# Another order for a kernel's first loads and last matrix products, with a PSUM bank for the last step

## The chip, the cores and the metric

One core of a Trainium2 chip. The time is device time of one execution, in microseconds (us). TensorE multiplies matrices, ScalarE (ACT in the profile), VectorE (DVE) and GpSimd (POOL) do the elementwise work, and SyncE (SP) issues transfers. Transfers of ScalarE and SyncE go through queues of their own (q10 and q1 in the profile), those of GpSimd through q0; 16 DMA engines serve them all.

## What is computed

Four layers run over x, 128 sequences of 64 steps with 256 numbers each, and each adds its result to x: a gated recurrence conditioned on a vector per sequence (`cond`), a layer of 16 experts chosen by token number, and two more recurrences. Cut to what matters here:

```python
# layer 0: gates from x, from the state h and from the conditioning vector
vz, vr, vh = video @ C_z + b_z, video @ C_r + b_r, video @ C + b
z = sigmoid(x_t @ W_z + h @ U_z + vz)
r = sigmoid(x_t @ W_r + h @ U_r + vr)
h = (1 - z) * h + z * tanh(x_t @ W + r * h @ U + vh)
# layer 1: experts; the token number (ids) gives the expert and the slot of each row
# layer 2
gate = sigmoid(h @ Wh.T + z_t @ Wz.T + b);  h = tanh(h * (1 - alpha) + gate * z_t)
# layer 3
h = tanh(h @ Wh + x_t @ Wx + b)
# each layer: x = x + its h of all steps
```

## The kernel before

Everything is held with features on the partitions: `xs` keeps x for all 64 steps as 256 numbers per partition and step, with `cond` in front of step 0. Two steps make a pair; there are NP = 32 pairs. The kernel has three phases: layer 0 step by step (with the routing of the token numbers beside it), the experts, and then layers 2 and 3 together, layer 3 running one to two pairs behind layer 2.

Each engine has its own program, in the order in which it is written; semaphores join them. Products with a state are full float32 (`prod32`, 8 matmuls, recorded at line 450). Products with an input are done for a whole pair in three passes over a high and a low part (`prod_split`, 12 matmuls, line 471): ScalarE copies the high part (for weights at line 760, for x at line 772), VectorE subtracts it for the low part (line 1161).

The head. SyncE issues the first loads from line 331 on, ScalarE those at lines 749 (`cond`) and 751 (the three conditioning matrices `wc`, in the order z, h, r). TensorE warms up on zeros, waits for `cond` and the first `wc`, and does 24 matmuls with `wc`, 8 per gate; ScalarE adds the biases from `vec` (line 897) after the high part of the same gate's weights. Then TensorE does the 36 matmuls of the first pair with the split weights `wr_g` (`project_x`), again in the order z, h, r. VectorE's order at the head is: low part of x, low part of z, four operations on `id_i` (lines 1115 to 1118), one on `vec`, low part of h, the one-hot of the experts (line 1122), low part of r.

The tail. In `last_pair`, called with t = 62, `step2` is the state product of layer 2 (two per pair, banks `G`), `step3` that of layer 3 (banks `Q`), `proj3` the product of layer 3 with a pair of inputs, and `single3` the same product for one step, in float32. `step3(62)` adds to what `single3(62)` left in half a bank, `step3(63)` to the other half. ScalarE's `state3` (line 1041) makes state t of layer 3 from `step3(t)`, `gate2` (line 1029) and `state2` (line 1035) belong to layer 2, and VectorE adds the state of layer 2 to x (line 1491), which is the input of `single3`. The result leaves in two ways: SyncE stores x after layer 2, and GpSimd's `add_h3` adds the states of layer 3 of a pair to it with an accumulating transfer (line 1643). For the last such pair, steps 60 and 61, it waits for state 61. Steps 62 and 63 are added by VectorE (line 1559) and stored by SyncE (line 429). Then SyncE waits for all stores, and each engine ends with a drain (line 83). The banks `REC` (4 and 5) hold the receptance products of layer 1 until pair 31 and are not used in the last pairs.

Of the kernel before, what the change touches and what calls it, by code (L numbers as in the profile page):

```python
# [36 lines left out]
ACT = mybir.ActivationFunctionType  # L37
# [3 lines left out]
B, T, D = 128, 64, 256  # L41
K = D // P
W = K * B
# [10 lines left out]
U_R, U_Z, U_H, L2_H, L3_H = range(5)  # L54
# [13 lines left out]
Q = P // 4  # L68


def wait_past(eng, sem, count):

    if not isinstance(count, int) or count > 0:
        eng.wait_ge(sem, count)
# [7 lines left out]
def build(nc, x, cond, ids, cmats, mats, smats, vecs, w_key, w_value, out, turned, rows, yrows):  # L82
    with ExitStack() as ctx:
        scope = [ctx]

        def sb(name, shape, dt=F32):
            return scope[0].enter_context(nc.sbuf_tensor(name, shape, dt))

        def sem(name):
            return ctx.enter_context(nc.semaphore(name))  # L90
# [3 lines left out]
        def pair_of(bk):  # L94
            return bk[:, :].rearrange("p (o s b) -> p o s b", o=K, s=2)


        xs = sb("xs", [P, (T + 1) * W])
        wm = sb("wm", [P, 5, K, D])
# [22 lines left out]
        with ExitStack() as phase:  # L122
# [11 lines left out]
            id_i = sb("id_i", [P, T], I32)  # L134
# [32 lines left out]
        with ExitStack() as phase:  # L167
# [9 lines left out]
            h3 = sb("h3", [P, 4, W])  # L177
# [7 lines left out]
        c_in, vec_in, id_in = sem("c_in"), sem("vec_in"), sem("id_in")  # L185
# [77 lines left out]
        def pair(n, before=0):  # L263

            return bass.ds(n * 2 * W + (1 - before) * W, 2 * W)

        def half(k):
            return slice(k * B, (k + 1) * B)

        def split_of(tile):  # L270

            return lambda c, k: tile[:, c, :, k, :]
# [3 lines left out]
        wx = wm[:, U_R, :, :]  # L276
# [51 lines left out]

        @block.sync
        def _(sp):  # L330
            sp.dma_start(xs[:, pair(0)], x[:, 0:2 * W]).then_inc(x0_in, 16)
            sp.dma_start(wsrc[:, S_Z, :, :], smats[:, S_Z, :, :]).then_inc(ws_in[S_Z], 16)
            sp.dma_start(id_i[:, :], ids).then_inc(id_in, 16)
            sp.dma_start(vec[:, :, :], vecs).then_inc(vec_in, 16)
            sp.dma_start(wsrc[:, S_H, :, :], smats[:, S_H, :, :]).then_inc(ws_in[S_H], 16)
            sp.dma_start(wsrc[:, S_R, :, :], smats[:, S_R, :, :]).then_inc(ws_in[S_R], 16)
            sp.dma_start(xs[:, pair(1)], x[:, 2 * W:4 * W]).then_inc(x1_in, 16)
            sp.dma_start(wm[:, U_R:U_H + 1, :, :], mats[:, U_R:U_H + 1, :, :]).then_inc(um_in, 16)
# [99 lines left out]
        def _(pe):  # L438
# [3 lines left out]
            def prod32(dst, w, rhs, start=False, ready=None):  # L442

                for k in range(K):
                    if ready:
                        pe.wait_ge(ready[0], ready[1] + k + 1)
                    for o in range(K):
                        mm = pe.matmul(dst(o), w[:, k, o * P:(o + 1) * P], rhs(k),  # L450
                                       start=start and o == 0 and k == 0, stop=k == K - 1, skip_group_check=True)
                return mm
# [13 lines left out]
            def prod_split(bk, m, rhs, first=0, last=6 * K, seeds=False):  # L466


                passes = [(o, k, a, b) for o in range(K) for k in range(K) for a, b in ((HI, HI), (HI, LO), (LO, HI))]
                for o, k, a, b in passes[first:last]:  # L470
                    mm = pe.matmul(pair_of(bk)[:, o, :, :], wr_of(m)[:, m % 3, a, k, o * P:(o + 1) * P], rhs(b, k),  # L471
                                   start=not seeds and (o, k, a, b) == (0, 0, HI, HI), stop=False, skip_group_check=True)
                return mm

            def step_of(bk, s):
                return lambda o: pair_of(bk)[:, o, s, :]
# [10 lines left out]
            for g in ORDER:  # L487
                for part in range(2):
                    pe.matmul(gates[g][0][:, part * D:(part + 1) * D], zeros_r[:, 0:P], zeros_r[:, :],
                              start=part == 0, stop=True, skip_group_check=True)  # L490
# [142 lines left out]
            G, Q, REC, Y = bank[0:2], bank[2:4], bank[4:6], bank[6:8]  # L633
# [15 lines left out]
            def proj3(n, q):  # L649
                pe.wait_ge(x3_lo, n + 1)  # L650
                prod_split(Q[q], S_L3, split_of(x3s)).then_inc(x3_used, 1)

            def step3(t, q, s):
                pe.wait_ge(h3_ready, t + 1)
                prod32(step_of(Q[q], s), wm[:, L3_H, :, :], lambda k: h3[:, (2 * q + s - 1) % 4, half(k)])\
                    .then_inc(p3_mm, 1)

            def step2(t, q, s, banks=G):

                prod32(step_of(banks[q], s), wm[:, L2_H, :, :], lambda k: h2[:, 1 - s, half(k)],  # L660
                       ready=(h2_ready, 2 * t)).then_inc(g_mm, 1)
# [23 lines left out]
                    turn_y(2, 0, s, 2)  # L685
                proj2(1, 1)

            def single3(t, q, s):
                pe.wait_ge(x3_ready, t + 1)
                prod32(step_of(Q[q], s), wx, lambda k: xs[:, t * W + W + k * B:t * W + W + (k + 1) * B], start=s == 0)  # L690

            def last_pair(t, q):
                step2(t, q, 0)
                step3(t - 3, q, 1)
                proj3(NP - 2, 1 - q)
                step2(t + 1, q, 1)
                step3(t - 2, 1 - q, 0)
                pe.wait_ge(wx_in, 16)
                single3(t, q, 0)
                step3(t - 1, 1 - q, 1)  # L700
                single3(t + 1, q, 1)
                step3(t, q, 0)
                step3(t + 1, q, 1)

            def pair_c(n, q, i, ahead):
                if isinstance(n, int) and n >= NP - 1:
                    if n == NP - 1:
                        last_pair(2 * n, q)
                    return
# [33 lines left out]
        def _(act):  # L743
# [2 lines left out]

                act.wait_ge(zeros_set, 1)

            act.dma_start(xs[:, 0:W], cond).then_inc(c_in, 16)
            for m in ORDER:  # L750
                act.dma_start(wc[:, m, :, :], cmats[:, m, :, :]).then_inc(cm_in[m], 16)

# [248 lines left out]
            G, Q, REC = bank[0:2], bank[2:4], bank[4:6]  # L1001
# [18 lines left out]
            def high_x3(n):  # L1020
                own_wait()
                act.wait_ge(x3_ready, 2 * n + 2)
                wait_past(act, x3_used, n)
                act.activation(flat(x3s, HI), xs[:, pair(n)], ACT.Copy).then_inc(x3_hi, 1)

            def gate2(t, q, s, banks=G):
                act.wait_ge(g_mm, t + 1)
                for k in range(K):
                    act.activation(g2[:, half(k)], pair_of(banks[q])[:, k, s, :], ACT.Sigmoid,  # L1029
                                   bias=vec[:, V_B2, k:k + 1]).then_inc(g_sig, 1)  # L1030

            def state2(t, s):
                for k in range(K):
                    act.wait_ge(pre_ready, 2 * t + k + 1)
                    act.activation(h2[:, s, half(k)], pre[:, half(k)], ACT.Tanh).then_inc(h2_ready, 1)

            def state3(t, q, s, i):
                wait_past(act, summed[q], i * 16)
                act.wait_ge(p3_mm, t + 1)
                for k in range(K):  # L1040
                    a = act.activation(h3[:, 2 * q + s, half(k)], pair_of(Q[q])[:, k, s, :], ACT.Tanh,  # L1041
                                       bias=vec[:, V_B3, k:k + 1])
                a.then_inc(h3_ready, 1)

            def last_pair(n, q, i):
                t = 2 * n
                state3(t - 4, q, 0, i - 1)
                high_x3(n - 1)
                gate2(t, q, 0)
                state2(t, 0)  # L1050
                state3(t - 3, q, 1, i - 1)
                gate2(t + 1, q, 1)
                state3(t - 2, 1 - q, 0, i)
                state2(t + 1, 1)
                state3(t - 1, 1 - q, 1, i)
                state3(t, q, 0, i)
                state3(t + 1, q, 1, i)

            def pair_c(n, q, i, ahead):
                if isinstance(n, int) and n >= NP - 1:  # L1060
                    if n == NP - 1:
                        last_pair(n, q, i)
                    return
                if exists(n - 1):
                    high_x3(n - 1)
                if exists(n):
                    gate2(2 * n, q, 0)
                if exists(n - 2):
                    state3(2 * n - 4, q, 0, i - 1)
                if exists(n):  # L1070
                    state2(2 * n, 0)
                if ahead and exists(n + RA, start=RA):
                    high_xr(n + RA, 1 - parity(q), parity(q), 2)
                if exists(n - 2):
                    state3(2 * n - 3, q, 1, i - 1)
                if exists(n):
                    gate2(2 * n + 1, q, 1)
                if exists(n + 2):
                    high_x2(n + 2)
                if exists(n):  # L1080
                    state2(2 * n + 1, 1)
                if ahead and exists(n + RA, start=RA):
                    receptance(n + RA, REC[parity(q)])
# [624 lines left out]
```

## Time and profile before

| | us |
|---|---|
| median of 3 executions | 776.59 |
| lowest and highest | 776.4 and 779.82 |
| the profiled execution | 776.68 |
| its span, first to last instruction | 775.0 |

The profile is that of one execution. The span goes from the first to the last instruction, the time of the execution has a little around it (1.68 us). Rows of a timeline give the start and the duration in us, the engine, the line, the operation, what is written and read, how many instructions are merged, and in brackets the idle time before them with what ended it. An engine's name with a small q is its sequencer, which issues transfers and waits. Matmuls overlap: eight of them are recorded as 1.06 to 1.16 us, while the next eight start 0.9 us after them.

### The profile page before, as it was taken

The page shows a single profiled execution, that of the slowest core. Times are in us where ns is not written, and L with a number is a line of the kernel's source. Part 1 is how long each engine was busy: PE and PEld are TensorE (multiplying, and loading weights), DVE is VectorE, ACT ScalarE, POOL GpSimd, SP SyncE. Part 2 cuts the span into 40 slices and gives each one's busy share as a digit, 9 for nine tenths or more (in the row PEclk, how much of TensorE's full clock was granted, in tenths as well). Part 3 has the DMA queues.
Part 4 walks back from the last instruction along what each step waited for, and adds up shares of the span by engine and source line. Part 5 has one row for each costly group of instructions (what it writes and reads, how often), then busy time and mean ns, then how long its engine had stood idle before and what let it go on. Part 6 is the DMA issues. An engine that isn't in the chain of part 4 may idle for free.

```text
span 775.0 us, 18588 instructions
## 1 busy us (share of the span) xinstructions
PE 761.2 (98%) x6182; PEld 742.2 (96%) x6182; DVE 620.6 (80%) x1439; ACT 500.2 (65%) x1196; POOL 227.7 (29%) x233
## 2 busy tenths in 40 slices
PE   8999999999999999999999999999999999999996
PEld 8999999999999999989999999998999999999996
DVE  5788777777777777769899998888888887787773
ACT  7455655555555555667777777765666766667663
POOL 2112664333333333400000000025343343444411
PEclk9999999999999999999999999999999999999999
DMA  9956675463333333266665676323345454555544
GB/s 334 333 136 172 178 194 147 122 189 81 81 81 82 81 82 82 74 177 188 195 195 167 190 207 173 99 75 103 83 92 114 82 94 110 99 112 117 121 82 69
DMA packets 119059, 104.44 MB, mean 135 GB/s; under 512 B 72674, under 2 KB 97769, under 8 KB 118882
## 3 DMA queue, kind: packets, MB, share of 16 engines
q1 hardware_dynamic: 107826, 78.19, 35.2%
q0 software_dynamic: 10608, 24.77, 15.8%
q10 hardware_dynamic: 576, 0.92, 0.3%
q8 instruction: 19, 0.31, 0.2%
q14 instruction: 30, 0.25, 0.1%
HBM read 54.30 MB, written 49.68 MB: 134 GB/s over the span
## 4 chain that ended last, share of the span: by engine, by line
PE 93%; DVE 3%; DMA 2%; ACT 1%; issue 1%; ACTq 0%; DVEq 0%; POOLq 0%; SPq 0%
PE bank L450 36%; PE bank L471 32%; PE bank L609 12%; PE bank L595 11%; PE bank L641 2%; DMA wc<-cmats 1%; DMA ein<-rows 1%; DMA yrow<-yrows,slot_i 0%; DMA rows<-ein,slot_i 0%; DMA yrows<-yo 0%; DVE xs L1475 0%; DVE rr L1463 0%; DVE pos L1149 0%; DVE bank L1185 0%; ACT h L1041 0%
## 5 line engine op out<-in xcount | busy, mean ns | idle before, releaser
L450 PE MATMUL bank<-h,wm 128*128 128x128 f32 x2032 | 248.7, 275 | 1.0 <-ACT h L1041 0.8
L450 PEld LDWEIGHTS bank<-h,wm 128*128 128x128 f32 x2032 | 237.4, 192 | 1.9 <-ACT h L1041 1.0
L471 PE MATMUL bank<-xsp,wr_g 128*128 128x256 f32 x1152 | 166.2, 289 | 0.0
L471 PEld LDWEIGHTS bank<-xsp,wr_g 128*128 128x128 f32 x1152 | 144.1, 189 | 0.0
L1634 POOL DMA_INDIRECT yrow<-yrows,slot_i x64 | 72.1, 1127 | 212.0 <-DMA yrows<-yo 191.4
L1588 POOL TENSOR_TENSOR xs<-xs,h 128x256 f32<-128x256 f32 x63 | 45.5, 723 | 184.9 <-DVE h L1334 176.9
L609 PEld LDWEIGHTS bank<-wvr,hidr 128*128 128x128 f32 x768 | 94.3, 192 | 1.2
L609 PE MATMUL bank<-wvr,hidr 128*128 128x256 f32 x768 | 94.6, 283 | 0.0
L595 PE MATMUL bank<-einr,wkr 128*128 128x512 f32 x384 | 90.1, 390 | 0.0
L595 PEld LDWEIGHTS bank<-einr,wkr 128*128 128x128 f32 x384 | 71.1, 188 | 14.1
L1597 POOL DMA_INDIRECT rows<-ein,slot_i x64 | 75.8, 1184 | 14.3 <-issue 11.5
L871 ACT ACTIVATE rg<-bank 128x256 f32<-128x256 f32 x63 | 24.1, 383 | 77.7 <-PE bank L450 77.4
L450 PE MATMUL bank<-rg,wm 128*128 128x128 f32 x504 | 66.8, 275 | 0.8 <-DVE rg L1317 0.7
L1643 POOL DMA_DIRECT2D out<-h x31 | 30.1, 972 | 127.6 <-ACT h L1041 115.4
L1481 DVE TENSOR_TENSOR gz<-g,xs 128x128 f32<-128x128 f32 x128 | 33.9, 290 | 36.6 <-ACT g L1029 36.5
L450 PEld LDWEIGHTS bank<-rg,wm 128*128 128x128 f32 x504 | 61.5, 191 | 1.3 <-DVE rg L1317 1.2
L1395 DVE TENSOR_TENSOR hsq<-hrel 128x512 f32<-128x512 f32 x64 | 44.2, 691 | 16.5 <-ACT hrel L958 13.1
L471 PE MATMUL bank<-x2s,wr 128*128 128x256 f32 x384 | 53.1, 287 | 0.7 <-DVE x2s L1161 0.7
L958 ACT ACTIVATE hrel<-bank 128x512 f32<-128x512 f32 x64 | 38.3, 599 | 22.9 <-PE bank L595 22.9
L471 PE MATMUL bank<-x3s,wr 128*128 128x256 f32 x384 | 53.0, 286 | 0.1
L1029 ACT ACTIVATE g<-bank,vec 128x128 f32<-128x128 f32 x128 | 40.0, 363 | 19.8 <-PE bank L450 18.5
L1041 ACT ACTIVATE h<-bank,vec 128x128 f32<-128x128 f32 x128 | 40.0, 367 | 19.0 <-PE bank L450 19.0
(155 smaller groups left out, 1243.4 us busy)
## 6 DMA issues: line engine op xcount, KB each, us to landing
rows<-zeros SPq DMA_DIRECT2D x4, 2048.0 KB
wkv<-w_key SPq DMA_DIRECT2D x16, 512.0 KB, 4.3
wkv<-w_value SPq DMA_DIRECT2D x16, 512.0 KB, 5.0
out<-xs SPq DMA_DIRECT2D x31, 256.0 KB, 3.2
out<-h POOLq DMA_DIRECT2D x31, 256.0 KB, 4.2
turned<-quad SPq DMA_DIRECT2D x244, 32.0 KB, 1.8
ein<-turned SPq DMA_DIRECT2D x61, 128.0 KB, 2.1
ein<-rows SPq DMA_DIRECT2D x60, 128.0 KB, 2.9
```

Source lines behind the costliest of these rows:

```text
L450: mm = pe.matmul(dst(o), w[:, k, o * P:(o + 1) * P], rhs(k), start=start and o == 0 and k == 0, stop=k == K - 1, skip_group_check=True)
L471: mm = pe.matmul(pair_of(bk)[:, o, :, :], wr_of(m)[:, m % 3, a, k, o * P:(o + 1) * P], rhs(b, k), start=not seeds and (o, k, a, b) == (0, ...
L595: mm = pe.matmul(HB[f % 2][:, :], wkr[:, u, a, k, f * P:(f + 1) * P], einr[:, b, k, :], start=k == 0 and (a, b) == (HI, HI), stop=k == K - ...
L609: mm = pe.matmul(OB[2 * u + s // 2][:, (s % 2) * D:(s % 2 + 1) * D], hidr[:, a, f, s * P:(s + 1) * P], wvr[:, u, b, f, :], start=f == 0 an ...
L958: act.activation(hrel[:, f % 2, :], HB[f % 2][:, :], ACT.Relu).then_inc(rel_ready, 1)
L1029: act.activation(g2[:, half(k)], pair_of(banks[q])[:, k, s, :], ACT.Sigmoid, bias=vec[:, V_B2, k:k + 1]).then_inc(g_sig, 1)
L1041: a = act.activation(h3[:, 2 * q + s, half(k)], pair_of(Q[q])[:, k, s, :], ACT.Tanh, bias=vec[:, V_B3, k:k + 1])
L1395: dve.tensor_tensor(hsq[:, f % 2, :], hrel[:, f % 2, :], hrel[:, f % 2, :], ALU.mult)\
L1481: dve.tensor_tensor(gz[:, half(k)], g2[:, half(k)], xs[:, bass.ds(t * W + W + k * B, B)], ALU.mult)\
L1588: pool.tensor_tensor(xs[:, at(t)], xs[:, at(t)], h[:, 1 - u, :], ALU.add).then_inc(x1_ready, 1)
L1597: pool.indirect_dma_start(rows, bass.IndirectOffsetOnAxis(slot_i[:, t:t + 1], axis=0), row[:, u, :], None, bounds_check=last_slot, oob_is_ ...
L1634: pool.indirect_dma_start(yrow[:, u, :], None, yrows, bass.IndirectOffsetOnAxis(slot_i[:, t:t + 1], axis=0), bounds_check=zero_row, oob_is ...
```

## The change

At the head, the load of `cond` is issued by SyncE as its first transfer and no longer by ScalarE; and the load of the token numbers, `id_i`, stands behind the weights of gate h instead of ahead of `vec`. At the tail, in the last pair, TensorE does step 60 of layer 3 ahead of step 63 of layer 2 and step 61 ahead of the single product of step 62; the single product of step 63 comes behind step 62 and, with step 63, goes to a bank of its own, `REC[1]`, with a start flag of its own. ScalarE's order in the last pair is changed in the same way: state 60 ahead of the gate of step 63, state 61 ahead of the last state of layer 2.

```diff
         def _(sp):
+            sp.dma_start(xs[:, 0:W], cond).then_inc(c_in, 16)
             sp.dma_start(xs[:, pair(0)], x[:, 0:2 * W]).then_inc(x0_in, 16)
             sp.dma_start(wsrc[:, S_Z, :, :], smats[:, S_Z, :, :]).then_inc(ws_in[S_Z], 16)
-            sp.dma_start(id_i[:, :], ids).then_inc(id_in, 16)
             sp.dma_start(vec[:, :, :], vecs).then_inc(vec_in, 16)
             sp.dma_start(wsrc[:, S_H, :, :], smats[:, S_H, :, :]).then_inc(ws_in[S_H], 16)
+            sp.dma_start(id_i[:, :], ids).then_inc(id_in, 16)
             sp.dma_start(wsrc[:, S_R, :, :], smats[:, S_R, :, :]).then_inc(ws_in[S_R], 16)
...
-            def step3(t, q, s):
+            def step3(t, q, s, banks=Q):
                 pe.wait_ge(h3_ready, t + 1)
-                prod32(step_of(Q[q], s), wm[:, L3_H, :, :], lambda k: h3[:, (2 * q + s - 1) % 4, half(k)])\
+                prod32(step_of(banks[q], s), wm[:, L3_H, :, :], lambda k: h3[:, (2 * q + s - 1) % 4, half(k)])\
                     .then_inc(p3_mm, 1)
...
-            def single3(t, q, s):
+            def single3(t, q, s, banks=Q):
                 pe.wait_ge(x3_ready, t + 1)
-                prod32(step_of(Q[q], s), wx, lambda k: xs[:, t * W + W + k * B:t * W + W + (k + 1) * B], start=s == 0)
+                prod32(step_of(banks[q], s), wx, lambda k: xs[:, t * W + W + k * B:t * W + W + (k + 1) * B], start=True)
 
             def last_pair(t, q):
                 step2(t, q, 0)
                 step3(t - 3, q, 1)
                 proj3(NP - 2, 1 - q)
+                step3(t - 2, 1 - q, 0)
                 step2(t + 1, q, 1)
-                step3(t - 2, 1 - q, 0)
+                step3(t - 1, 1 - q, 1)
                 pe.wait_ge(wx_in, 16)
                 single3(t, q, 0)
-                step3(t - 1, 1 - q, 1)
-                single3(t + 1, q, 1)
                 step3(t, q, 0)
-                step3(t + 1, q, 1)
+                single3(t + 1, q, 1, REC)
+                step3(t + 1, q, 1, REC)
...
-            act.dma_start(xs[:, 0:W], cond).then_inc(c_in, 16)
             for m in ORDER:
                 act.dma_start(wc[:, m, :, :], cmats[:, m, :, :]).then_inc(cm_in[m], 16)
...
                 state2(t, 0)
                 state3(t - 3, q, 1, i - 1)
+                state3(t - 2, 1 - q, 0, i)
                 gate2(t + 1, q, 1)
-                state3(t - 2, 1 - q, 0, i)
+                state3(t - 1, 1 - q, 1, i)
                 state2(t + 1, 1)
-                state3(t - 1, 1 - q, 1, i)
                 state3(t, q, 0, i)
-                state3(t + 1, q, 1, i)
+                state3(t + 1, q, 1, i, REC)
```

## Rows read from the trace of the kernel before

**Rows 1.** The page, chain that ended last, share of the span by engine

```profile
PE 93%; DVE 3%; DMA 2%; ACT 1%; issue 1%; ACTq 0%; DVEq 0%; POOLq 0%; SPq 0%
```

**Rows 2.** The same chain in order of time, head: start us, us, what

```profile
1.28 4.70 DMA wc<-cmats
...
6.11 2.92 PE bank L450 x24
9.03 4.24 PE bank L471 x36
...
17.40 0.40 ACT hh L871
```

**Rows 3.** Timeline, issues of the first loads on either queue

```profile
0.82 0.42 ACTq L749 DMA_DIRECT2D xs<-cond  x1
0.83 0.39 SPq L331 DMA_DIRECT2D xs<-x  x1
...
1.28 1.41 ACTq L751 DMA_DIRECT2D wc<-cmats  x3
1.28 0.42 SPq L332 DMA_DIRECT2D wsrc<-smats  x1
```

**Rows 4.** Loads issued before 1.7 us, then to 3.2: KB, median us to landing

```profile
xs<-x SPq DMA_DIRECT2D x1, 256.0 KB, 3.7
wc<-cmats ACTq DMA_DIRECT2D x1, 256.0 KB, 4.7
wsrc<-smats SPq DMA_DIRECT2D x1, 256.0 KB, 4.4
xs<-cond ACTq DMA_DIRECT2D x1, 128.0 KB, 3.9
...
wc<-cmats ACTq DMA_DIRECT2D x3, 256.0 KB, 5.0
wsrc<-smats SPq DMA_DIRECT2D x1, 256.0 KB, 5.4
id_i<-ids SPq DMA_DIRECT2D x1, 32.0 KB, 4.4
```

**Rows 5.** Queues from 5 to 6 us: packets, MB, share of 16 DMA engines

```profile
q10 hardware_dynamic: 186, 0.34, 90.1%
```

**Rows 6.** Timeline of ScalarE and VectorE, the split weights of the first pair

```profile
5.66 0.63 ACT L760 ACTIVATE wr_g<-wsrc 128x512 fp32r<-128x512 f32 x1 [0.42 <-DMA wsrc<-smats]
...
6.33 0.69 DVE L1161 TENSOR_TENSOR wr_g<-wsrc,wr_g 128x512 fp32r<-128x512 f32 x1 [0.36 <-ACT wr_g L760]
...
8.81 0.69 DVE L1161 TENSOR_TENSOR wr_g<-wsrc,wr_g 128x512 fp32r<-128x512 f32 x1 [0.80 <-ACT wr_g L760]
...
10.67 0.69 DVE L1161 TENSOR_TENSOR wr_g<-wsrc,wr_g 128x512 fp32r<-128x512 f32 x1
```

**Rows 7.** Timelines of the tail: TensorE, then ScalarE, VectorE and GpSimd

```profile
761.54 1.95 PE L450 MATMUL bank<-h,wm 128*128 128x128 f32 x16
763.33 1.06 PE L450 MATMUL bank<-xs,wm 128*128 128x128 f32 x8
764.26 1.16 PE L450 MATMUL bank<-h,wm 128*128 128x128 f32 x8
...
766.20 1.16 PE L450 MATMUL bank<-h,wm 128*128 128x128 f32 x8
...
761.15 0.61 ACT L1041 ACTIVATE h<-bank,vec 128x128 f32<-128x128 f32 x2
...
764.10 0.51 ACT L1035 ACTIVATE h<-pre 128x128 f32<-128x128 f32 x2
764.64 0.42 DVE L1491 TENSOR_TENSOR xs<-xs,h 128x256 f32<-128x256 f32 x1 [0.53 <-ACT h L1035]
...
766.44 0.86 POOL L1643 DMA_DIRECT2D out<-h  x1 [3.52 <-ACT h L1041]
```

**Rows 8.** End of the kernel, line 83: ns min/median/max, first and last start us

```profile
L83 POOLq DRAIN  x1: 8301/8301/8301, 766.4 to 766.4; - x1
...
L83 SPq DRAIN  x1: 7/7/7, 772.5 to 772.5; - x1
```

More of the change, by code:

```diff
@@ L1035, in state2, with state3 @@
                     act.activation(h2[:, s, half(k)], pre[:, half(k)], ACT.Tanh).then_inc(h2_ready, 1)
-            def state3(t, q, s, i):
+            def state3(t, q, s, i, banks=Q):
                 wait_past(act, summed[q], i * 16)
@@ L1040, in state3 @@
                 for k in range(K):
-                    a = act.activation(h3[:, 2 * q + s, half(k)], pair_of(Q[q])[:, k, s, :], ACT.Tanh,
+                    a = act.activation(h3[:, 2 * q + s, half(k)], pair_of(banks[q])[:, k, s, :], ACT.Tanh,
                                        bias=vec[:, V_B3, k:k + 1])
```

## The prediction

> **What bounds the kernel now.** I read the page first: the chain that ended last lies on TensorE for 93% of the span [rows 1]. So only a change that moves the head of that chain, its few breaks, or what stands behind its end can move the time. The diff touches nothing in the loops between, so two places count, and I read them separately.
>
> The head. The chain in order of time [rows 2] opens with the load of `wc` on ScalarE's queue; the first product starts at 6.11 us when it has landed, then come 24 products with `wc` (2.92 us) and 36 with `wr_g` (4.24 us, 0.118 each), without a break. At 17.40 the chain goes over to ScalarE and VectorE, so whatever the head gains or loses up to there is handed on.
>
> The tail. The chain of waits stops at the last add, but the span does not. The end-of-kernel rows [rows 3] show GpSimd's queue in one drain of 8.3 us from 766.4, so until 774.7, while SyncE's queue, which waits for the last store, reaches its own drain at 772.5. The span is 775.0. So the last event that decides the end is GpSimd's last accumulating store, issued at 766.44 [rows 4], which `add_h3` holds until state 61 of the last recurrence is there, and not the products and stores of states 62 and 63, which come after it. What comes after state 61 has 2.2 us of room (774.7 less 772.5).
>
> **The head, part by part.** Two edits: the load of `cond` goes from first place on ScalarE's queue to first place on SyncE's, and `id_i` falls from third to sixth place there. Nothing is added; only the order changes.
>
> Issue slots. One issue takes some 0.47 us (three of `wc` in 1.41) [rows 5]. So the three `wc` loads are issued 0.46 us earlier (at 0.82, not 1.28), the first `x` load and the first `wsrc` load (gate z) one slot later, `vec` and the second `wsrc` (gate h) keep their slot, `id_i` moves from slot three to slot six, 1.4 us later, and the third `wsrc`, the next `x` loads, `wm` and the zero fill behind them are issued one slot later. The last group costs nothing as long as it stands in line behind the same bytes.
>
> Bytes. With issue plus time to landing [rows 5, 6], the loads land in pairs, one from either queue: `x` (256 KB) at 4.5 beside `cond` (128) at 4.7, `wsrc` z (256) at 5.7 beside the first `wc` (256) at 6.0. Then SyncE's queue has only `id_i` (32 KB) and `vec` (128 rows of 16 numbers, so 8 KB), in small pieces, and ScalarE's queue takes 90% of the DMA engines' time between 5 and 6 us [rows 7], so the second and third `wc` are there at 6.7 and 7.5. In KB brought in: 384 at 4.7, 896 at 6.0, 1184 at 6.7, 1448 at 7.5, and 1704 with `wsrc` h at 8.1.
> In the new order the pairs are `cond` and the first `wc` (384 KB, so at 4.7), `x` and the second `wc` (896, at 6.0), `wsrc` z and the third `wc` (1408, so at 7.4), then `vec`, `wsrc` h (still 8.1) and `id_i` (about 8.2). In either pair before, SyncE's load came 0.2 to 0.3 ahead of its partner, so I take `wsrc` z at 7.2, against 5.7: 1.5 us later. The small loads that let ScalarE's queue run ahead now stand behind it.
>
> What the gain is: `wc` at 4.7, 6.0 and 7.4 lets the 24 products end at about 8.4 instead of 9.03. What it runs into: the 36 products need the split of `wsrc`, made by ScalarE and VectorE [rows 8]. ScalarE makes the high part of z at 5.66, VectorE the low part at 6.33, then the routing of `id_i` (from about 7.0), the low part of h at 8.81 after 0.80 us of waiting, the one-hot, and the low part of r at 10.67, done at 11.36. The third dozen of products starts at 9.03 + 24 x 0.118 = 11.86. So a late `wsrc` z has 0.80 + 0.50 = 1.3 us of room, and 1.5 us uses it up: the third dozen starts 0.2 us later than now, though the first starts earlier. `id_i` at 8.2 is just ahead of its use (7.0 + 1.5 = 8.5) and adds nothing. What is queued behind on VectorE, the one-hot and the first states, shifts by the same 0.2 us.
> Sum for the head: +0.2 us. Its bounds: -0.4 (only the issue slots move, below), and +0.8 (`wsrc` z with its partner at 7.5 gives +0.5; `id_i` at 8.8, 0.3 us after its use, gives the rest).
>
> The Trainium skill, page "DMA: Bandwidth & Descriptors", section "Issuing engines are not separate DMA queues", says that DMAs from different engines interleave on the same 16 DMA engines, and that spreading them saves only the issue time. By that rule taken alone the head gains one slot, the first rival below; the pairs in the rows speak for the interleaving, while the 90% says that what stands opposite in the other queue decides as well.
>
> **The tail, part by part.** On TensorE now: the products of `x3s` end at 761.54, step 63 of the gated recurrence (`step2`) and step 60 of the last one (`step3`) follow as 16 products until 763.33, so step 60 starts at 761.54 + 8 x 0.112 = 762.43; step 61 starts at 764.26 and step 62 at 766.20 [rows 4]. From step to step that is 1.94 us: 0.9 of products, then drain, two activations and the handover. TensorE's other work, 0.9 us a time, lies in the 1.04 us between. So the recurrence is bound by its own links from step 60 on.
> The change puts step 60 ahead of step 63 of the other. It then needs only state 59, which ScalarE makes from 761.15 for 0.61 us [rows 4], so it starts at 761.8 and not 762.43; step 61 at 761.8 + 1.94 = 763.75, 0.5 earlier than 764.26. The 8 products put off fill the gap between step 60 and step 61 (0.9 in 1.04), and ScalarE's order is changed with them: state 60 until 763.7 (0.6 us, just ahead of step 61), the gate of step 63 as long again from 763.9 on, when its products are through, and state 61 from 765.0 to 765.65. No clash. So state 61, GpSimd's last store and, if its drain is as long as now, the end of the span come 0.5 us earlier. Bounds: 0 (the drain ends by something else than its start) to -0.6 (the whole 762.43 less 761.8).
> The third piece, the bank of its own in `REC` with the start flag, lets the single product of step 63 come behind step 62, in TensorE's last gap instead of ahead of step 62. Its input is then ready at 765.65 + 0.51 + 0.42 = 766.6, as the other recurrence's last state (L1035) and the add behind it (L1491) [rows 4] now stand behind state 61 on ScalarE; the gap opens at 766.6 too (765.7 + 0.9). If that is late, only step 63 and the last store are late, and these have the 2.2 us of room. So I cost the bank at nothing, either way; its cover is the drain, and if that went, the last add would still be 0.5 earlier.
>
> **How the numbers follow.** Head +0.2, tail -0.5: -0.3 us. The profiled execution took 776.68 us (span 775.0), 0.09 above the median of 776.59; so 776.3. Its own range, 775.9 to 776.8.
> - Forecast, 776.3: chance 0.5.
> - Rival: the head gains. Only the issue slots move, `wsrc` z comes 0.46 later and stays inside its 1.3 us of room, and the 24 products start 0.4 earlier. For it: each queue issues in slots of 0.47; against it: the pairs and the 90%. -0.4 - 0.5: 775.7. Chance 0.2.
> - Rival: the end does not follow. GpSimd's drain is one row, and nothing in the trace shows what ends it; if it is not its last issue, head +0.2, tail 0: 776.8, a hair slower. The change then would not do at the end what it does on TensorE. Chance 0.15.
> - Rival, slower: VectorE becomes the bound of the head. `wsrc` z at 7.5 and `id_i` at 8.8 put the low part of r 0.8 us later. It decides from the point at which the two take more than 1.3 us of room plus the 0.5 that the tail gives. If GpSimd's drain stands still as well, 777.4; with the tail, 776.9. Chance 0.1.
> - The rest, 0.05: something in neither place.
>
> All of these lie within 0.5% of the time before (3.9 us), about what a measurement of this kernel can tell from no change. The three runs shown reach from 776.4 to 779.82, so one of them alone is 0.4% off. For the range I take 775.3 (the gaining rival and 0.4 below it) to 777.7 (the slow rival and 0.3 above). Faster by over 0.5%: 0.02; slower: 0.04, for a cost that no row shows; within: 0.94.
>
> **What would show it right or wrong.** In the profile after: the first product with `wc` at 4.8 to 5.0 with short breaks before the second and third eight; the split of z on ScalarE at 7.2 and not 5.66; VectorE without its 0.80 us wait, or waiting for `id_i`; the third dozen of the 36 starting at about 12.1. If the split of z comes at about 6.1, the gaining rival holds. At the end: 8 products of step 60 right behind those of `x3s` with about 0.3 us of waiting, step 61 half a microsecond ahead, and GpSimd's drain again some 8.3 us from its last store. A drain that is longer by 0.5 us makes the third case. The forecast as a whole would be wrong if the time moved by over 1 us either way, since no row of these two places holds that much.

## The result, and the profile after

(A reading aid: in the prediction the group numbers from 3 on are shifted against the list of rows. Its rows 3 are Rows 8, its rows 4 are Rows 7, and its rows 5, 6, 7 and 8 are Rows 3, 4, 5 and 6. From here on the numbers are those of the list.)

| | median us | lowest to highest | executions |
|---|---|---|---|
| before | 778.37 | 776.27 to 779.99 | 21 |
| after | 777.09 | 776.06 to 778.56 | 21 |

The ratio is 0.9984, with a 95% interval of 0.9976 to 0.9992: 1.3 us less, between 0.6 and 1.9. The forecast was 776.3 us and a difference of -0.3 us. The time lies in the forecast range and within 0.5% of before; the interval of the difference leaves out -0.3. Two things in the table are worth more than the median. The fastest executions of the two kernels are 0.2 us apart, and before spreads over 3.7 us: 6 of its 21 executions lie at 776.3 to 776.6, 8 at 777.7 to 778.8 and 7 at 779.5 to 780.0. Of after, 14 of 21 lie between 776.88 and 777.62. The change took away long executions rather than time from a short one.

The profiled execution of after took 776.96 us; that of before, 776.68, lies with its shortest six. So the two profiles show after as slower. First the page of after, its span and the shares of the chain that ended last:

```profile
span 775.2 us, 18588 instructions
...
PE 92%; DVE 3%; DMA 2%; ACT 1%; issue 1%; SPq 0%; ACTq 0%; DVEq 0%; POOLq 0%
```

TensorE still carries the chain, as in [rows 1]. Now the loads of after that were issued from 1.7 to 3.2 us (KB, median us to landing):

```profile
wc<-cmats ACTq DMA_DIRECT2D x2, 256.0 KB, 5.1
wsrc<-smats SPq DMA_DIRECT2D x2, 256.0 KB, 5.8
id_i<-ids SPq DMA_DIRECT2D x1, 32.0 KB, 5.4
vec<-vecs SPq DMA_DIRECT2D x1, 8.0 KB, 5.7
```

The timeline of TensorE in the head of after (start us, us, instruction):

```profile
4.43 4.52 PE L451 MATMUL bank<-xs,wc 128*128 128x128 f32 x24
...
9.08 3.20 PE L472 MATMUL bank<-xsp,wr_g 128*128 128x256 f32 x24
...
12.47 1.63 PE L472 MATMUL bank<-xsp,wr_g 128*128 128x256 f32 x12 [0.18 <-DVE wr_g L1161]
```

And the timelines of ScalarE and VectorE beside it:

```profile
7.61 0.63 ACT L760 ACTIVATE wr_g<-wsrc 128x512 fp32r<-128x512 f32 x1 [1.71 <-DMA wsrc<-smats]
...
8.27 0.69 DVE L1161 TENSOR_TENSOR wr_g<-wsrc,wr_g 128x512 fp32r<-128x512 f32 x1 [1.64 <-ACT wr_g L760]
...
8.88 0.19 DVE L1115 TENSOR_SCALAR id_i<-id_i 128x64 int32<-128x64 int32 x1
...
11.72 0.69 DVE L1161 TENSOR_TENSOR wr_g<-wsrc,wr_g 128x512 fp32r<-128x512 f32 x1
```

Beside [rows 2, 6]: the products with `wc` start 1.68 us earlier (4.43, not 6.11) but take 4.52 us for 24 and not 2.92. The split of z starts at 7.61, not 5.66, and the last split at 11.72, not 10.67. It holds the third dozen of products until 12.47; in before these came without a break, at 11.70:

```profile
11.70 1.57 PE L471 MATMUL bank<-xsp,wr_g 128*128 128x256 f32 x12
```

The chain in order of time of after says the same. It opens with another load than in [rows 2], and the handover to ScalarE comes at 18.23, not 17.40:

```profile
1.74 5.84 DMA wsrc<-smats
...
12.47 1.63 PE bank L472 x12
...
18.23 0.40 ACT hh L871
```

The tail, TensorE in after, and then GpSimd:

```profile
761.02 1.68 PE L472 MATMUL bank<-x3s,wr 128*128 128x256 f32 x12
762.80 3.09 PE L451 MATMUL bank<-h,wm 128*128 128x128 f32 x24
765.73 1.06 PE L451 MATMUL bank<-xs,wm 128*128 128x128 f32 x8
766.67 1.16 PE L451 MATMUL bank<-h,wm 128*128 128x128 f32 x8
767.66 1.06 PE L451 MATMUL bank<-xs,wm 128*128 128x128 f32 x8
...
766.91 0.86 POOL L1643 DMA_DIRECT2D out<-h  x1 [3.00 <-ACT h L1041]
```

and the end of the kernel in after (ns, first and last start us), to set beside [rows 8]:

```profile
L83 POOLq DRAIN  x1: 8110/8110/8110, 766.9 to 766.9; - x1
...
L83 SPq DRAIN  x1: 7/7/7, 772.9 to 772.9; - x1
```

The products of `x3s` start 1.00 us later than in before (this row of before stands just ahead of the first of [rows 7]):

```profile
760.02 1.68 PE L471 MATMUL bank<-x3s,wr 128*128 128x256 f32 x12
```

GpSimd's last store comes only 0.47 us later (766.91, not 766.44), so the new tail gains 0.53 us from the `x3s` products on; its idle time ahead, 3.00 us against 3.52 in [rows 7], is the same 0.5. Head plus 1.0, tail less 0.5, and a last drain that is 0.19 us shorter (8.11, not 8.30): that makes the profile of after 0.28 us longer. It can't make the median 1.3 us shorter. The profiles hold the forecast's two terms; the executions hold something else.

### The profile page after: what moved, and what is told of

It is laid out like the page before. It is cut to its first block, busy times and chain, and to the rows that moved or that the text cites. A ratio compares the mean times of both kernels' runs of the same rounds, so it can differ in the third digit from the quotient of the medians.

```text
span 775.2 us, 18588 instructions
## 1 busy us (share of the span) xinstructions
PE 763.2 (98%) x6182; PEld 743.8 (96%) x6182; DVE 620.7 (80%) x1439; ACT 500.0 (64%) x1196; POOL 227.7 (29%) x233
## 4 chain that ended last, share of the span: by engine, by line
PE 92%; DVE 3%; DMA 2%; ACT 1%; issue 1%; SPq 0%; ACTq 0%; DVEq 0%; POOLq 0%
PE bank L451 36%; PE bank L472 31%; PE bank L610 12%; PE bank L596 11%; PE bank L642 2%; DMA wsrc<-smats 1%; DMA ein<-rows 1%; DMA yrow<-yrows,slot_i 0%; DMA rows<-ein,slot_i 0%; DMA yrows<-yo 0%; DVE xs L1475 0%; DVE wr_g L1161 0%; DVE rr L1463 0%; DVE pos L1149 0%; DVE bank L1185 0%
```

## The experiments

The theory formed from the two profiles: TensorE runs the head at either of its two clocks, 1.2 or 2.4 GHz, and the moment at which it rises differs from execution to execution. Before leaves TensorE idle for 1.48 us ahead of the `wc` products and then runs work that everything waits for (its row of the timeline is below); after has no gap there and runs this work while it must wait for `wsrc` z anyway. The rival: the load order gains in itself. All ratios are to before on the same chip, whose median was 778.8 us beside each group of kernels. They come from all executions, and so differ a little from the ratio of two medians.

```profile
6.11 2.92 PE L450 MATMUL bank<-xs,wc 128*128 128x128 f32 x24 [1.48 <-DMA wc<-cmats]
```

**The two parts alone, and the clock in the old head.** The head alone is before with

```
+ sp.dma_start(xs[:, 0:W], cond)        # first on SyncE
- sp.dma_start(id_i[:, :], ids)         # third; now behind wsrc S_H
- act.dma_start(xs[:, 0:W], cond)
```

> Only the head of the change: cond first on SyncE's queue, id_i behind the weights of gate h; the tail is that of the kernel before. Theory clock: TensorE's clock rises from 1.2 to 2.4 GHz at a moment that differs between executions; in the kernel before the critical products with wc run from 6.11 us on and lose time wherever the rise comes later than that, while in the new order the head waits for the weights of gate z until 9.1 us anyway, so a late rise costs nothing. Then the median is 0.5 to 1.2 us below the kernel before beside it (whose median was 778.4), though the profile's head is 0.8 us longer than the shown profile of before, and the times lie closer together. Rival tail: the gain of the whole change is the tail's alone, and the head costs its 0.8 us: 0.6 to 1.0 us above the kernel before.

Measured: 776.83 us, 0.9983 (0.9972 to 0.9995). Of 12 executions 8 lie at 776.4 to 777.3 and 4 at 778.7 to 779.3. The median is 2.0 us below before, more than expected, and the spread is hardly less: 3.0 us, against 3.4 beside it.

The tail alone is after with these three lines put back.

> Only the tail of the change: step 60 and 61 ahead, the last single product behind step 62 with a bank of its own; the head is that of the kernel before. Theory clock: 0.5 us below the kernel before, with the same wide spread of some 3.5 us, and where its profiled execution is a slow one the first record of the full clock lies after 6.1 us and the 24 products with wc take over 2.92 us. Rival tail: 1.2 us or more below the kernel before.

Measured: 778.47 us, 0.9998 (0.9987 to 1.0009); one execution at 775.88, the other 11 at 778.0 to 779.1. So the gain of the median comes with the head; whether the tail's 0.5 us is in this number can't be told, the interval reaching from 1.0 us less to 0.7 more. The profile is of a long execution (span 777.4). TensorE's timeline in its head, which is that of before:

```profile
6.04 4.26 PE L450 MATMUL bank<-xs,wc 128*128 128x128 f32 x24 [1.41 <-DMA wc<-cmats]
10.05 4.49 PE L471 MATMUL bank<-xsp,wr_g 128*128 128x256 f32 x36
```

The same 24 products that took 2.92 us in [rows 2] take 4.26 here. Windows of the same profile (us, busy time and instructions of PE, PEld, DVE, ACT and POOL, granted clock, DMA share, GB/s):

```profile
7.00:8.00 1.00, 1.00 (x7) 1.00 (x6) 0.82 (x5) 0.00 (x0) 0.00 (x0) 1.00 1.03 389
9.00:10.00 1.00, 1.00 (x11) 1.00 (x10) 0.43 (x1) 1.00 (x3) 0.00 (x0) 1.00 0.96 399
330.50:333.00 2.50, 0.63 (x6) 0.57 (x6) 0.00 (x0) 0.60 (x1) 0.00 (x0) 1.00 0.90 326
333.00:336.50 3.50, 3.50 (x18) 3.48 (x17) 1.29 (x2) 1.25 (x3) 0.00 (x0) 0.52 0.47 103
336.50:340.00 3.50, 3.50 (x17) 2.83 (x16) 1.91 (x3) 2.73 (x5) 0.00 (x0) 0.99 1.09 286
```

Between 7 and 8 us TensorE touches 7 products, between 9 and 10 it touches 11, both times busy throughout. The trace records the rise to 2.4 GHz at 8.86 us; the column shows 1.00 before that only because no record of the clock lies earlier. And there is a second place, which the theory had not named: after an idle stretch ahead of the experts, where TensorE waits for `ein` (busy 0.63 of 2.50 us), the granted clock is 0.52 for 3.5 us, so 1.2 GHz. Against the profile of before this head costs 18.67 - 17.40 = 1.27 us at the handover, and the `x3s` products start 3.04 later, so the second place costs some 1.8.

Two more kernels change the clock in the old head and nothing else: one has three more warming steps in the gap (their products aren't used), one is without the four warming steps that all others begin with.

```
+ keep_warm(3, zeros)                   # just before pe.wait_ge(c_in, 16)
```

> The kernel before with keep_warm(3) more between the priming products and the wait for cond, 6 recorded products that fill most of TensorE's idle time from 4.64 to 6.11. They write a bank that is started anew afterwards. Theory clock: the rise comes sooner or as soon, so the median falls by 0.5 to 2 us towards 776.5 and the spread shrinks. Rival tail (or: the clock doesn't matter): no change within 0.3 us.

Measured: 776.94 us, 0.9985 (0.9971 to 0.9998), 9 of 12 at 776.2 to 777.3, the other three at 778.8, 779.0 and 780.8: the median fell as expected, the spread didn't shrink. TensorE's timeline:

```profile
4.43 1.48 PE L482 MATMUL bank<-zeros 128*128 128x128 f32 x6
6.16 3.22 PE L450 MATMUL bank<-xs,wc 128*128 128x128 f32 x24 [0.24 <-DMA wc<-cmats]
```

```
- keep_warm(4, zeros)
```

> The kernel before without its keep_warm(4) at the start, so that TensorE does only the six priming products before it waits for cond. Theory clock: the rise to the full clock comes later, well behind 6.11; the 24 products at half the clock take 5.1 instead of 2.9 us and more of the 36 are slow too, so the median is 1 to 4 us above the kernel before. Rival: no change within 0.3 us.

Measured: 780.3 us, 1.0021 (1.0009 to 1.0032). TensorE's timeline:

```profile
6.12 5.46 PE L450 MATMUL bank<-xs,wc 128*128 128x128 f32 x24 [2.67 <-DMA wc<-cmats]
```

All 24 at 0.228 us, against 0.122 in [rows 2]: every one at the lower clock. The old order with its gap filled gains what the new order gains (0.9985 and 0.9983). As far as these intervals tell, the order gains through the clock and not through earlier loads. With the gap filled only the head is mended, which leaves the long executions that both kernels still have.

**The second place.** After, and the head alone, each with

```
+ keep_warm(8, ident)                   # in turn_first, before pe.wait_ge(ein_in[0], 16)
```

> The changed kernel with eight keep_warm products (16 recorded) on TensorE just ahead of the wait for the first expert's rows, where it idles some 2.1 us from 329.9 to 332.0. Theory clock: in a part of the executions the granted clock falls to 1.2 GHz shortly after this idle stretch (in the profile of the tail-only kernel from 333.1 to 336.5) and costs some 1.7 us; with the idle time filled the executions at 778.1 to 778.6 go, and the median is 0.1 to 0.5 us below the 777.1 of the changed kernel with a highest time under 777.8. Rival: the high executions have another cause; then some of them stay and the median is the same.

> Only the head of the change, with the same filling ahead of the experts: differs from e5 in the tail alone, and runs beside it. If the span ends by GpSimd's drain, and this by its last store, e6 is 0.5 us above e5 (0.3 to 0.7). If the tail's half microsecond doesn't reach the end, the two are equal within 0.2.

Measured: 776.83 us (776.39 to 777.38), 0.9968 (0.9956 to 0.998); and 777.31 (776.64 to 778.08), 0.9978 (0.9969 to 0.9987). None of these 17 executions lies above 778.1; of the 33 of after and of the head alone without the added line, 7 do. The windows of the first, for the stretch in which the clock had dropped above:

```profile
330.00:332.40 2.40, 2.09 (x19) 1.89 (x17) 0.00 (x0) 0.60 (x1) 0.00 (x0) 1.00 0.99 344
332.40:335.00 2.60, 2.56 (x21) 2.56 (x22) 1.10 (x2) 1.09 (x2) 0.00 (x0) 1.00 0.25 81
```

The two kernels differ by the tail alone, and their medians by 0.48 us (their ranges overlap). From the last `x3s` products to GpSimd's last store it is 5.90 us in the first (761.42 to 767.32) and 6.42 in the second (760.94 to 767.36), 0.52 less with the new tail. Their rows for GpSimd's last store, first of after with the line added, then of the head alone with it:

```profile
767.32 0.87 POOL L1644 DMA_DIRECT2D out<-h  x1 [3.00 <-ACT h L1042]
```

```profile
767.36 0.86 POOL L1644 DMA_DIRECT2D out<-h  x1 [3.53 <-ACT h L1042]
```

The same for before with both gaps filled, the old order and the old tail:

> The kernel before with both warm-ups, ahead of its first products and ahead of the experts, and nothing of the change. Theory clock: the spread of the kernel before is that of the clock at these two places, so this lies at 776.3 to 777.2 with under 1.3 us between its lowest and highest, as low as the changed kernel. Rival: some executions at 778 and more stay.

Measured: 777.55 us (776.86 to 777.9), 0.9984 (0.9973 to 0.9994). The spread is gone as foreseen, 1.0 us where before beside it spreads over 3.8; the level is 0.35 above the expected one.

The mean granted clock of each execution helps to tell which of the two places made it long. (A low clock counts in it wherever it lies, also at the end; the time ahead of the first record counts as 1.00, so a late rise at the head doesn't show.) Of the 68 executions of before beside these kernels, 34 have a mean of 0.995 or 0.996, and they took 777.97 us or more; of the 29 executions of the three kernels with the second gap filled and the old end, none has less than 0.997. Another 17 of the 68 took 778.3 to 778.9 us at a mean of 0.999. That leaves at most 2.3 us of low clock in them (0.0015 of 777 us, twice, as the clock is halved), so not the 3.5 us of the second place. In the head alone and in before with its gap filled, all 9 executions at 0.999 lie below 777.0, and the 7 long ones that these two still have are at 0.995 to 0.997: the kind at 0.999 goes when the head is changed. It is some 2.0 us longer than the executions of before at 776.5 to 776.9, and no profile of one is on record; the late rise above cost 1.27, so the size of this part is not shown.

**What ends the kernel.** After with the `keep_warm(8, ident)` line, and with GpSimd's last store (steps 60 and 61) replaced by adds of VectorE and stores of SyncE, as steps 62 and 63 already have them (the lines that set it; indices and counts go with them):

```
- store_x3(NP - 2, 0, NP // 2 - 1)      # SyncE
- for t in range(T - 2, T):             # SyncE's stores, VectorE's adds
+ for t in range(T - 4, T):
- if exists(n - 2, end=NP - 1):         # GpSimd, add_h3
+ if exists(n - 2, end=NP - 2):
```

> e5 with one more edit: the states of steps 60 and 61 too are added by VectorE and stored by SyncE, and GpSimd's accumulating store for that pair is dropped, so that its last one is that of steps 58 and 59, issued some 4 us earlier. Theory drain: the span ends 4.06 us after GpSimd's last store has landed (the same in six profiles); with that gone the end is SyncE's wait for its own last store, 2.0 to 2.2 us sooner, and the kernel is 2.0 to 2.2 us below e5. Rival: the drain of GpSimd is a fixed tail of the program whatever it stored last; then no change within 0.3 us.

Measured: 774.59 us (774.46 to 774.85), 0.994 (0.9927 to 0.9954), 2.24 below the kernel that it was made from. Its end:

```profile
L83 POOLq DRAIN  x1: 8120/8120/8120, 762.5 to 762.5; - x1
...
L83 SPq DRAIN  x1: 7/7/7, 772.5 to 772.5; - x1
```

GpSimd's drain ends at 770.7 and no longer decides; SyncE's last wait does, and the span is 772.7.

**Trying for more at the head.** To that kernel: the low parts of gates h and r ahead of the routing on VectorE.

> e7 with one more edit at the head: VectorE makes the low parts of the weights z, h and r one after the other and only then routes the ids and makes the one-hot. Theory: in the changed kernel the head's chain goes through VectorE's order (third dozen of products waits until 12.47); without the 0.9 us of routing and the 1.2 us one-hot in it that dozen starts at about 11.9 to 12.1, limited by ScalarE and TensorE, so 0.4 to 0.7 us below e7. Rival: the head is bound by the clock or by the landing of the weights; then no change within 0.2 us.

Measured: 774.57 us, 0.9941 (0.9927 to 0.9954): no gain. The 36 products run without a break, and then wait for something else. TensorE's timeline, then VectorE's, of this kernel:

```profile
8.77 4.48 PE L471 MATMUL bank<-xsp,wr_g 128*128 128x256 f32 x36
13.74 0.46 PE L450 MATMUL bank<-h,wm 128*128 128x128 f32 x2 [0.49 <-DVE h L1310]
...
12.05 1.22 DVE L1122 TENSOR_TENSOR onehot<-eidx,ef 128x1024 f32<-128x1024 f32 x1
13.30 0.49 DVE L1310 TENSOR_TENSOR h<-zg,hh 128x128 f32<-128x128 f32 x2
```

The one-hot now lies just ahead of the first state, which comes at 13.30. So in the next kernel it goes behind that state as well (`route_ones()` in the first spare time of the recurrence):

> e8 with the one-hot moved behind the first state and the low part of the second pair of x on VectorE: in e8 the third dozen of products no longer waited (11.67, 12.01 in e7), but the first state stood behind the one-hot until 13.3 and the next products began 0.2 us later than in e7. With the one-hot behind it the state is there at 12.5 and these products follow at 13.0 to 13.2: 0.3 to 0.6 us below e7. Rival: the chain at 17.8 goes over to VectorE anyway, which then still has the one-hot's 1.2 us to do: no change within 0.2 us.

Measured: 774.51 us, 0.9945 (0.9926 to 0.9963): none again. VectorE's timeline:

```profile
11.84 0.49 DVE L1311 TENSOR_TENSOR h<-zg,hh 128x128 f32<-128x128 f32 x2 [0.22 <-ACT hh L871]
...
13.61 1.21 DVE L1122 TENSOR_TENSOR onehot<-eidx,ef 128x1024 f32<-128x1024 f32 x1
14.86 1.22 DVE L1131 TENSOR_TENSOR_SCAN count<-carry,onehot 128x512 f32<-128x512 f32 x1
16.12 0.49 DVE L1318 TENSOR_TENSOR rg<-rg,h 128x128 f32<-128x128 f32 x2
```

The first state is 1.46 us earlier, 0.52 of it because z came earlier (its split begins at 6.77, against 7.29), but one-hot and count are due by then and stand ahead of `rg` of the next step, at 16.12. VectorE has this work to do somewhere, and in both places tried it lands on the path.

**The order by itself, once the clock is mended.** The kernel without GpSimd's last store, with the old load order and `keep_warm(3, zeros)` in its gap:

> e7 with the load order of the kernel before (cond on ScalarE's queue, id_i third) and keep_warm(3) more ahead of the wait for cond: it compares the two load orders where neither is left with TensorE idle ahead of its first products. Theory clock: the new order's gain was the clock and no better order of the loads, so with the warm-up the old order, whose head is 0.3 to 0.8 us shorter in the profiles, is 0.1 to 0.8 us below e7 (774.6). Rival: the new order is better in itself; then this is 0.3 us or more above e7.

Measured: 774.11 us (773.78 to 775.15), 0.9939 (0.992 to 0.9957). And the same kernel with `cond` first on SyncE but `id_i` back in third place:

> e7 with id_i back in its third place, ahead of vec: of the head only the load of cond is moved. From the profile of the changed kernel id_i landed at 8.6 and was used at 8.9, behind the low part of z, so it held nobody up: no change against e7 within 0.2 us. Rival: id_i and vec, in small pieces, make room for the loads opposite, so their place decides when the weights of gate z land; with id_i behind them nothing changes for z either, but those of gate h come 0.1 us later.

Measured: 774.59 us (773.9 to 775.08), 0.9942 (0.9924 to 0.9961). The ranges overlap, with each other and with the 774.46 to 774.85 of the new order (measured on another chip, where before had the same median): between the three orders nothing is separated, and the old one is not behind. It has the lowest median of all here; like the others made from that kernel it is 0.6% below before.

## Why the prediction was right or wrong

**The head's chain: right place, wrong question.** The prediction costed the head in one execution. Set side by side, the profiles say what decides in either order. (Rise: first record of 2.4 GHz in the trace. z: landing of the first `wsrc`. Handover: start of `hh` on ScalarE in the chain.)

| kernel | order | rise us | 24 `wc` products us | z us | handover us |
|---|---|---|---|---|---|
| before | old | 5.35 | 2.92 | | 17.40 |
| before, gap filled | old | 6.80 | 3.22 | | 17.76 |
| before, both gaps filled | old | 7.10 | 3.41 | | 17.85 |
| tail alone | old | 8.86 | 4.26 | | 18.67 |
| before, none warm | old | 12.29 | 5.46 | | 20.32 |
| last pair on VectorE, gap filled | old | 6.34 | 16 in 2.13, 8 in 1.16 | | 17.93 |
| head alone | new | 5.15 | | 6.72 | 17.36 |
| last pair on VectorE | new | 4.77 | | 7.12 | 17.82 |
| `id_i` third | new | 5.54 | | 7.32 | 18.02 |
| after | new | 7.12 | | 7.58 | 18.23 |
| head, experts' gap filled | new | 7.38 | | 7.71 | 18.45 |
| after, experts' gap filled | new | 5.08 | | 7.89 | 18.58 |

The two kernels with another order on VectorE are left out. In the old order the handover goes up with the rise of the clock in five of the six kernels. The sixth, in the last row of the old order, has an early rise and a late handover: its last eight products waited for the third `wc`, which was there at 8.36 (7.54 in before). Its chain:

```profile
2.24 6.12 DMA wc<-cmats
...
8.40 1.16 PE bank L449 x8
```

So the landing of a load can move the old head too. In the new order the handover doesn't follow the rise (5.08 goes with the latest handover): it is the landing of z plus 10.64 to 10.74 us in all six. So the change swaps one variable for another. The old head is at its best where the clock rises early, as in the profile of before; where it rises late it loses time, 1.27 us in the tail alone. The new head waits for z between 6.7 and 7.9 and lets the clock rise meanwhile. That is the mechanism for which the prediction had no term, and the experiment that fills the old gap gives the same gain, within its interval, without any change of the order.

The Trainium skill, page "TensorE: Matmul & The Clock Gate", section "Part 1: The HAM clock gate (the "warmup" mystery)", says that how many products run at the low clock at the start differs from run to run of one kernel, and that the loss is under 1% of a usual span. The trace agrees: 5.35 and 8.86 us with the same head, and 1.27 us of 775.

**The head's term, +0.2: mis-sized in the profile.** The mechanism stood as written: `wsrc` z lands late, the room of 1.3 us is used up, and the third dozen waits for the low part of r. The profile shows 12.47 against the predicted 12.1, and +0.83 at the handover. The size that was off is the landing of z: it was put at 7.2; it was 1.74 + 5.84 = 7.58, and 6.72 to 7.89 over the six. The +0.83 stood almost whole at the start of the third dozen, which moved by 0.77 (11.70 in before; the prediction's 11.86 for it counts the products end to end, though they overlap). So the profile of after is the bound of +0.8, and with the tail the slower rival in which VectorE bounds the head: 776.9 was its time, 776.96 was measured in that execution. `id_i` landed at about 8.6 (issued at 3.2, 5.4 us to landing), between the predicted 8.2 and the bound of 8.8, and held nobody up: its use at 8.88 stands close behind the low part of z, begun at 8.27. The first product with `wc` came at 4.43, ahead of the predicted 4.8 to 5.0. The predicted end of these products, 8.4, was 8.95: the last eight began at 7.79, where TensorE's weight load had waited for the third `wc` (predicted at 7.4):

```profile
PEld bank L451 <- DMA wc<-cmats: 0.3, 1, 0.3
```

The Trainium skill, page "DMA: Bandwidth & Descriptors", section "Issuing engines are not separate DMA queues", says that issuing DMAs from several engines at once saves only the time it takes to issue them. For a single load the rows show more than that: the split of z began 1.95 us later (7.61, not 5.66) though its issue moved by 0.46, and 1.69 later (7.35) with `id_i` back in its third place, so the load of `cond` moves it. For the time as a whole no run contradicts the rule: no order beat the other once the clock was mended. The rival "the head gains" by 0.4 fell in the profile of after, where z left the room of 1.3 us; the head alone, with z at 6.72, comes nearest to it, and even there the handover is only 0.04 earlier than in before.

**The tail, -0.5: as predicted.** 0.53 in the profile, 0.48 between the medians of two kernels that differ in it alone. Step 60 goes first, the eight products put off fill the gap behind it, the single product of step 63 stands in the last gap (767.66), and the bank costs nothing that these rows show. The cover named for it, the drain, is there: it starts with GpSimd's last store and lasts about as long as before (8.11 and 8.30 us). The rival "the end does not follow" fell twice: the span followed the store, and without that store SyncE's end became the last, 2.24 us earlier. That is the room of 2.2 us that the prediction read from [rows 8].

**How the numbers follow: the step that failed.** "The profiled execution took 776.68 us, 0.09 above the median of 776.59; so 776.3." Three runs, of which two lay at 776.5 and one at 779.8, were taken for the level and the third for a stray. It was one of a third of before's executions: the median of 21 is 778.37. The spread of 3.4 us in three runs was the row that spoke for a term in the executions, and the text used it only as a width. The range held by luck: two errors of opposite sign, +1.8 in the level of before and -1.0 in the difference, add up to 0.8 us. The prediction also named a sign against itself, a move by over 1 us either way, "since no row of these two places holds that much". The move was 1.3 us (0.6 to 1.9), so by the measured ratio that sign came. The rows of the profile indeed hold no such amount; the step that failed is to take the rows of one short execution for all of them, with nothing in the sum for executions in which TensorE's clock rises late at the head, or falls ahead of the experts.

What is shown and what is argued: the old gap and the head's clock are shown, by kernels that fill it or widen it and by the handover. The drop of the clock ahead of the experts is seen in one profile; that it makes the other part of the long executions is inferred from the mean clocks, and from the absence of times above 778.1 in 29 executions of three kernels that fill that gap and keep the old end. Why the clock rises where it does no run shows, nor why before with both gaps filled lies 0.35 us above the expected level, nor why z lands 1.2 us earlier in one execution than in another.

## What to carry to other kernels

Before pricing an edit, look at the spread of the executions: where it is ten times the edit, the profile shows one of several cases, and the first thing to find is what differs between them. An idle gap of TensorE ahead of work that all else waits for is worth filling with products whose result nobody uses, if these end before the load lands; that was worth as much here as the new load order, and it works in the middle of a kernel too. And read the end of the span, not the end of the chain: an engine that stores last may drain on while all others are done.

## What the runs showed of the hardware that was not expected

- The rise to 2.4 GHz came between 4.8 and 8.9 us in kernels that all begin with the same four warming steps, and at 12.3 us where these were left out. The same wait of 1.87 us for `ein` was followed by 3.5 us at a granted clock of 0.52 in the profile of the tail alone, and by full speed in that of after: the 12 `xrs` products behind it took 2.91 and 1.66 us.
- GpSimd's drain at the end took 8.1 to 8.3 us in before, after and without the last store. In nine profiles it ended 4.06 us after the last store of GpSimd had landed (766.91 + 4.03 = 770.94, drain to 775.0 in after). In the five kernels without that store, where an earlier one became the last, it ended 4.02 us after that one's landing. From the store's issue it is 8.05 to 8.36 us, so the end follows the landing more closely than the issue.
